# Scaled transposes earlier in VectorE's block, and a group's first masked multiplies inside the output projection

**Profiler page.** One profiled execution on the slowest core, in us unless ns is written; L12 is line 12 of the kernel. 1 busy time (PEld: TensorE's weight loads), 2 busy tenths in 40 slices (PEclk: granted clock), 3 DMA queues, 4 the chain that ended last, 5 costly groups with the idle time before them and its releaser, 6 DMA issues.

```text
span 1728.7 us, 33324 instructions
## 1 busy us (share of the span) xinstructions
PE 1672.3 (97%) x8672; PEld 1310.5 (76%) x8672; DVE 1325.8 (77%) x2040; ACT 1002.0 (58%) x1985; POOL 536.3 (31%) x460
## 2 busy tenths in 40 slices
PE   7798999999999999999999999999999999999998
PEld 6686777877777777777777777777777777788876
DVE  6987888688868886888788878887888788863245
ACT  5455776477647764776477647754775567532221
POOL 2554443144314331442144323422442243210000
PEclk9999999999999999999999999999999999999999
DMA  4125454054405440444054315431453144112100
GB/s 159 58 95 168 128 128 124 8 129 126 120 14 127 130 113 24 123 126 109 26 125 128 105 31 130 124 98 35 128 127 93 44 120 118 45 42 69 36 25 37
DMA packets 175551, 159.58 MB, mean 92 GB/s; under 512 B 68896, under 2 KB 151072, under 8 KB 175392
## 3 DMA queue, kind: packets, MB, share of 16 engines
q1 hardware_dynamic: 175520, 159.22, 34.4%
HBM read 150.23 MB, written 8.91 MB: 92 GB/s over the span
## 4 chain that ended last, share of the span: by engine, by line
PE 35%; DVE 25%; issue 17%; ACT 14%; DMA 3%; ACTq 2%; DVEq 2%; SPq 1%; POOL 1%; POOLq 0%
PE ip L1151 20%; DVE xc L695 11%; PE ip L1004 9%; DVE m_sb L791 4%; PE ip L1208 3%; DVE xs L761 3%; ACT df L514 3%; ACT df L512 3%; ACT xc L441 3%; ACT work L446 2%; DVE work L754 2%; ACT w_hi L423 2%; DMA g_sb<-g_scratch 2%; DVE work L701 1%; PE yp L1004 1%
## 5 line engine op out<-in xcount | busy, mean ns | idle before, releaser
L1004 PE MATMUL ip<-x_hi,w_hi 128*128 128x512 f32 x1264 | 519.0, 411 | 3.9 <-DVE xc L695 1.7
L1004 PE MATMUL ip<-x_hi,w_lo 128*128 128x512 f32 x1264 | 500.6, 396 | 0.0
L1004 PE MATMUL ip<-x_lo,w_hi 128*128 128x512 f32 x1264 | 500.4, 396 | 0.0
L695 DVE SCALAR_TENSOR_TENSOR xc<-ip,prm,xc 128x510 f32<-128x510 f32 (+2 forms) x432 | 321.0, 743 | 29.2 <-ACT xc L441 12.4
L791 DVE SCALAR_TENSOR_TENSOR m_sb<-df,g_sb 128x384 f32<-128x384 f32 x512 | 266.9, 551 | 63.7 <-ACT df L514 46.8
L1004 PEld LDWEIGHTS ip<-x_hi,w_hi 128*128 128x128 f32 x1264 | 238.3, 189 | 64.5 <-issue 12.7
L512 ACT ACTIVATE df<-cum_i,neg_cum_j 128x256 f32<-128x256 f32 x512 | 239.5, 468 | 81.9 <-DVE m_sb L791 74.6
L1004 PEld LDWEIGHTS ip<-x_hi,w_lo 128*128 128x128 f32 x1264 | 238.4, 189 | 57.9
L1004 PEld LDWEIGHTS ip<-x_lo,w_hi 128*128 128x128 f32 x1264 | 238.8, 189 | 49.0
L381 POOL TENSOR_TENSOR work<-work 128x512 f32 (+1 forms) x128 | 189.0, 1495 | 234.3 <-DVE work L798 234.3
L317 POOL TENSOR_TENSOR w_lo<-w_raw,w_hi 128x1024 fp32r<-128x1024 f32 x71 | 157.8, 2222 | 246.0 <-ACT w_hi L423 244.9
(11 more groups left out here) (113 smaller groups left out, 2060.0 us busy)
## 6 DMA issues: line engine op xcount, KB each, us to landing
w_raw<-in_pack SPq DMA_DIRECT2D x64, 514.5 KB, 3.5
wo_raw<-out_pack SPq DMA_DIRECT2D x64, 257.0 KB, 2.7
cum_i<-cum_scratch SPq DMA_DIRECT2D x128, 128.0 KB, 2.3
cum_i<-cum_scratch SPq DMA_DIRECT2D x128, 112.0 KB, 2.3
cum_i<-cum_scratch SPq DMA_DIRECT2D x128, 96.0 KB, 2.2
cum_i<-cum_scratch SPq DMA_DIRECT2D x128, 80.0 KB, 2.1
cum_i<-cum_scratch SPq DMA_DIRECT2D x128, 64.0 KB, 2.3
g_scratch<-work SPq DMA_DIRECT2D x8, 768.0 KB, 3.6
```

The lines of the kernel that those rows point to most:

```text
L695: dve.scalar_tensor_tensor(o[:, :, s:], i[:, :, :L - s], prm[:, par, col + 3 - s:col + 4 - s], o[:, :, s:], ALU.mult, ALU.add).then_inc(co ...
L1004: last = pe.matmul(bank, r(w[:, par, at:at + P]), r(x[:, c, q * HALF:(q + 1) * HALF]), start=(n == 0), stop=(n == 3 * KC - 1))
```

**Old kernel.**

| | before |
|---|---|
| time, median of 3 | 1732.24 us |
| the profiled execution | 1730.53 us, span 1728.7 us |
| TensorE matmul busy | 1672.3 us (97%) |
| TensorE weight load busy | 1310.5 us (76%) |
| VectorE busy | 1325.8 us (77%) |
| ScalarE busy | 1002.0 us (58%) |
| GpSimd busy | 536.3 us (31%) |
| granted TensorE clock | 0.994 |

**Computes.**

```python
zxbcdt = hidden_states @ in_proj_w.T              # gate, xBC, dt
xBC = silu(causal_conv4(xBC) + conv_b)            # x, B, C
dt = softplus(dt + dt_bias); Adt = -exp(A_log) * dt
y[i] = sum_{j<=i} (C_i . B_j) * exp(cum_i - cum_j) * dt_j * x_j  +  D * x_i
y = y * silu(gate)
y = y * rsqrt(mean(y*y over the group) + EPS) * norm_w
x = layernorm(x + y @ out_proj_w.T)               # then the feed-forward layer
```

**Modification.** In VectorE's block `x_times_dt(k, 1)` moves from behind the taps of the first half to behind the first of its four scores. In the last block of a group, the scores of sequences 0 and 1 of the next group's first block move into the output projection, two behind each of its first two token tiles, and so do ScalarE's decays for sequences 1 and 2; the first chunk's low part (`rest`) is formed before the skip terms, its high part (`y_hi`) before the decays, and that one waits only for the group's first four blocks.

```diff
--- before.py
+++ after.py
@@ -517,7 +517,7 @@
             def y_hi(g, c):
 
                 t, b0 = chunk_tile(c)
-                act.wait_ge(y_mul, g * (2 * GB) + (2 * GB + (t >= TT // 2)))
+                act.wait_ge(y_mul, g * (2 * GB) + (2 * (b0 + 4) + (t >= TT // 2)))
                 act.wait_ge(yt_used if c % 2 == 0 else out_done, g * TT + (t + 1))
                 act.copy(r(yt_hi[:, c % 2, :, :]), y_sb[:, b0:b0 + 4, t * P:(t + 1) * P]).then_inc(yhi_done, 1)
 
@@ -540,21 +540,23 @@
                     act.wait_ge(y_mul, k * 2 + 1)
                     x_tap0(k + 1, 1, nxt)
                     x_tanh(k + 1, 0, nxt)
+                if last:
+                    y_hi(g, 0)
+                if ahead:
                     decay(k + 1, 0, heads=(0,))
                     x_tanh(k + 1, 1, nxt)
                     decay(k + 1, 0, heads=(1,))
                     gate_tanh(k + 1, 0, nxt)
                 if last:
-                    y_hi(g, 0)
-                if ahead:
-                    decay(k + 1, 1, heads=(0,))
-                if last:
                     y_hi(g, 1)
                     square(g, 0)
+                    if ahead:
+                        gate_tanh(k + 1, 1, nxt)
                 if ahead:
-                    decay(k + 1, 1, heads=(1,))
-                    decay(k + 1, 2, heads=(0,))
-                    gate_tanh(k + 1, 1, nxt)
+                    if not last:
+                        decay(k + 1, 1)
+                        decay(k + 1, 2, heads=(0,))
+                        gate_tanh(k + 1, 1, nxt)
 
             def square(g, t):
                 act.wait_ge(red_done, g * TT + (t + 1))
@@ -569,6 +571,10 @@
                         y_hi(g, 2 * t + 2)
                         square(g, t + 1)
                         y_hi(g, 2 * t + 3)
+                    if not final and t == 0:
+                        decay(g * GB + GB, 1)
+                    if not final and t == 1:
+                        decay(g * GB + GB, 2, heads=(0,))
                     if final and t >= 2:
                         turned_hi(t - 2)
 
@@ -806,37 +812,38 @@
 
             def one(k, par, g, ahead=True, last=False):
                 nxt = 1 - par
-                for b in (2, 3):
-                    for h in range(2):
-                        score(k, b, h)
+                score(k, 2, 0)
+                x_times_dt(k, 1, par)
+                score(k, 2, 1)
+                score(k, 3, 0)
+                score(k, 3, 1)
                 if ahead:
                     for s in range(1, TAPS):
                         x_tap(k + 1, 0, s, nxt)
-                x_times_dt(k, 1, par)
-                if ahead:
                     x_tap(k + 1, 1, 1, nxt)
                     x_tap(k + 1, 1, 2, nxt)
                     x_silu(k + 1, 0, nxt)
                     x_tap(k + 1, 1, 3, nxt)
+                if last:
+                    rest(g, 0)
                 dve.wait_ge(wo_in[par], (k - par) * 8 + 16)
                 y_skip(k, 0, par)
                 if ahead:
                     x_silu(k + 1, 1, nxt)
                 y_skip(k, 1, par)
-                if ahead:
-                    dve.wait_ge(g_in, (g + 1) * 16 + 16 if last else g * 16 + 16)
+                if last:
+                    if ahead:
+                        x_times_dt(k + 1, 0, nxt)
+                        gate(k + 1, 0, nxt)
+                    rest(g, 1)
+                else:
                     score(k + 1, 0, 0)
                     score(k + 1, 0, 1)
                     x_times_dt(k + 1, 0, nxt)
                     gate(k + 1, 0, nxt)
                     score(k + 1, 1, 0)
-                if last:
-                    rest(g, 0)
-                    rest(g, 1)
-                if ahead:
                     score(k + 1, 1, 1)
-                    if not last:
-                        gate(k + 1, 1, nxt)
+                    gate(k + 1, 1, nxt)
 
             def burst(g, final=False):
                 def sum_squares(t):
@@ -865,6 +872,10 @@
                                              ALU.mult, ALU.add).then_inc(out_free, 1)
                     if t + 1 < TT:
                         rest(g, 2 * t + 3)
+                    if not final and t < 2:
+                        dve.wait_ge(g_in, g * 16 + 32)
+                        score(g * GB + GB, t, 0)
+                        score(g * GB + GB, t, 1)
                     if final:
                         dve.wait_ge(out_free, (NG - 1) * TT + (t + 3))
                         moments(t)
```

**Forecast.** TensorE, busy 97% of the span, was taken as the bound, so only its gaps could be won: 23 + 7 = 30 us off 1732, less a few for what reappears elsewhere, gave 1704 us, range 1694 to 1717.

**After the run.** The kernel now needs 1.6% less time.

The changed kernel took 1703.38 us (median of 4 runs, 1702.58 to 1704.63) against 1731.05 us for the kernel before (4 runs): a ratio of 0.984, 95% interval 0.9827 to 0.9853. That is 27.7 us less.

What follows compares the result with a forecast made beforehand.

Steps and rivals of the forecast that it cites:

- what reappears elsewhere: Unplaced allowance: the terms' 30 us off 1732 less a few us, giving 1704 us.
- The first term: Middle of each block's masked products: transposes moved behind the first score remove TensorE's wait, about 23 us.
- the second: Each group's end: first sum of squares should end before TensorE asks, 7 us in the sum.
- 0.36 us for all 64: Gap before the second half's weight loads in the masked products: 64 x 0.36 = about 23 us removed.
- VectorE would not become the limit: Ahead of the gate: VectorE still idles 0.99 us, so it doesn't limit a block 0.4 us shorter.
- another 6 to 8 us: Groups' ends: two multiplies and one rest out of the first sum of squares' way save 6 to 8 us.
- the moved multiplies finding room in the output projection: Output projection: the four moved multiplies fit, as VectorE waits for TensorE in each step.
- the way to end slower: Projection: moved decays hold ScalarE, casts come late, 28 us lost; with 11 us in blocks 1741 us; chance slower 0.03.
- The 11 us: Blocks: ScalarE's later decay of block 3 eats half the gain per block, 11 us in the slower case.

**Why the forecast of the time was right, and one of its terms was not.**

**What the time was made of.** The forecast was 1704 us (range 1694 to 1717), as 1732 less 23 us for a gap inside every block's masked products and 7 us for a stall at every group's end, with some 2 us back for what reappears elsewhere; the kernel took 1703.4 us. The first term and its mechanism held, the second did not, and that the sum still came out was in part luck.

**The gap in the block was read rightly, and it is the main cause.** TensorE's second sixteen weight loads of a block waited 0.38 us for transposes that VectorE scaled late. Putting the scaling where VectorE had idled 0.67 us for ScalarE made the 32 loads one run of 2.58 us, and a step from block to block inside a group 0.39 us shorter (107.96 to 105.21 us for seven, in the mean of six groups). With that edit alone the kernel took 1710.8 us, 20.2 us less than 1731.0; the rest of the change alone took 1732.1 us, nothing. The forecast had taken 0.36 us for all 64: the gap was in fact 0.16 us in a group's first block and 0.6 us in its third and fifth. The gap hid in the matmul records, which overlap: TensorE showed 3.18 us of unbroken matmul work where its weight loads showed the hole. The Trainium skill, Perfetto Trace Analysis, "Identifying the Most-Contended Engine", says that matmul busy time is not a good measure of how close a kernel is to its limit, and that the busy share of the weight loads is one to use instead. The trace agrees: with the same matmuls to do, their busy time fell by 13.2 us (1672.3 to 1659.1), so it had held waiting too, while that of the weight loads stayed (1310.5 to 1309.0).

**The forecast that VectorE would not become the limit held**: its wait of 0.99 us ahead of the gate is unchanged.

**The term that failed: "another 6 to 8 us" from the groups' ends, with the moved multiplies finding room in the output projection.** By itself that part gave 0 (1732.1 against 1731.0 us; a group's period 171.03 for 171.04 us). The stall before the first sum, 1.06 us in the mean, did go, but 0.72 and 0.50 us appeared before the sums of tiles 2 and 3. The failed step was to look for room only on VectorE. ScalarE's moved decays need the banks that VectorE's moved multiplies free, and ScalarE works in order: it stood 1.77 us at a decay with the next tile's cast behind it. This had been named as the way to end slower, at 2 us twice per group; it was real, and came to 1.22 us per group. The 11 us that the same warning saw in the blocks did not come: the step from block to block shortened by about the gap, 0.39 us. With the decays one tile behind the multiplies both stalls were gone and a group took 167.05 us for 167.90.

**Why the total still came out.** The two parts do not add: 20.2 and about -1 us, but 27.7 together. At the groups' ends the coupling is the masked table of the next group. SyncE issued its load behind sixteen others, about 2.5 us after the last block's products began, and it landed 4.4 us later. VectorE's multiplies at the group's end waited for it (1.22 us with the transposes moved alone), so the first sum came no earlier when the block got shorter and the stall grew from 1.06 to 1.36 us. The change moved those multiplies into the projection, where the table had long landed. Issuing the load before the other loads shows it: with the moved transposes the kernel then took 1702.5 us, without any of the change at the groups' ends; that edit alone took 1727.6 us against 1732.2. The Trainium skill, DMA: Bandwidth & Descriptors, "Rules for kernel authors", advises to issue a transfer early and wait for it late; the 4.6 us (1732.16 - 1727.61) of the early load alone agree. Between the transposes alone and the whole change, the traces differ by 7.8 us: 0.6 us in each of six group periods (3.5 us), 1.5 us in the first group, 2.1 us in the last group, 1.1 us ahead of the first block, and -0.4 us in the tail. So the table can account for the six periods and at most part of the first group. Of the last group's part, 1.3 us lie at a one-time wait of ScalarE of 2.9 us that the whole change doesn't have; its cause and that of the rest are open. The groups' ends alone, too, had a one-time wait in the last group: VectorE stood 3.85 us, and that group's seven steps were 1.8 us longer than before. By the traces' spans the two parts are worth 8.2 us more together than singly, and 3.9 of these lie in the last group, so that nearly half of the coupling is not shown to be the table.

So the total was near by luck in part: a term that gives nothing by itself stood in for what the moved transposes lose at the groups' ends without it, and for time in the last group, neither of which the forecast had seen.

**What to carry to other kernels.**

When TensorE is 97% busy, read the gaps between its weight loads: a hole of 0.4 us in each of 64 blocks was worth more than 20 us. Before moving work of two engines that hand banks to each other, follow both engines' orders, and leave one step between the consumer that frees a bank and the producer that refills it. A load that is issued at a fixed point of another engine's program pins everything behind it; after each gain look at what now waits at the same place, since two changes can be worth more together than their single gains. Then check where in the trace the surplus lies before one cause is given for all of it.

**What was not expected of the hardware.**

**The same stall, unequal clocks.** Behind the stalls of the last block and the 3.67 us ahead of the last group's first sum, TensorE's granted clock falls from 2.4 to 1.2 GHz (from 1.00 to a half). Stretches of 4 us (TensorE's busy time and instructions, its granted clock, DMA share, GB/s) of the kernel after:

```profile
1454.00:1458.00 4.00, 0.99 (x5) 1.00 0.40 133
1458.00:1462.00 4.00, 3.75 (x11) 0.57 0.34 105
1462.00:1466.00 4.00, 4.00 (x20) 1.00 0.06 26
```

and of the one with the decays a tile later:

```profile
1450.00:1454.00 4.00, 1.84 (x8) 1.00 0.36 131
1454.00:1458.00 4.00, 2.89 (x8) 0.59 0.17 38
1458.00:1462.00 4.00, 4.00 (x12) 0.56 0.25 95
1462.00:1466.00 4.00, 4.00 (x19) 1.00 0.00 0
```

The code there is the same, and so is the stall of 3.67 us before it; a stall in the last block's products is 1.87 us in the first and 2.20 us in the second. One kernel ran most of one stretch at half clock, the other most of two, and its tail from the last block's products to the end of the span was 1.7 us longer (1699.0 - 1442.02 = 256.98 against 1700.8 - 1445.49 = 255.31). The clock lost in these stretches, worked out from the rows, is 4 x 0.43 = 1.7 us in the first and 4 x (0.41 + 0.44) = 3.4 us in the second, and the difference is that of the tails. So a tenth of a per cent can hang on how the clock answers such a stall. There is one trace of each, so whether this belongs to the kernel or to the execution is open.

**One-time waits for which the profile shows no reason.** In the last group, the first behind the loop over the groups, ScalarE stands about 3 us ahead of one cast, between the second and third blocks' products. From the timelines of the kernel before and, next, of the one with the transposes alone:

```profile
1388.29 0.62 ACT L538 CAST wo_hi<-wo_raw 128x512 f32 x1 [3.12 <-issue]
```

```profile
1369.20 0.62 ACT L538 CAST wo_hi<-wo_raw 128x512 f32 x1 [2.90 <-issue]
```

With the transposes alone the step from the second to the third block's products took 16.31 us, where the steps around it took 15.03 to 15.05. With the groups' ends changed alone the cast waits 1.01 us; the kernel after has no such wait. VectorE has one too, ahead of masked multiplies near the end of the last group: 3.85 us with the groups' ends changed alone and 1.65 us with the transposes alone, none in the kernels before and after. The cause was not tried.
